# Batch norms with the features on partitions, and a rearranged passage between two graph layers

**Profile.** One profiled execution on the slowest core, in us unless ns is written; L12 is line 12 of the kernel. 1 busy time (PEld: TensorE's weight loads), 2 busy tenths in 40 slices (PEclk: granted clock), 3 DMA queues, 4 the chain that ended last, 5 costly groups with the idle time before them and its releaser, 6 DMA issues.

```text
span 5408.8 us, 123946 instructions
## 1 busy us (share of the span) xinstructions
PE 3943.0 (73%) x24114; PEld 2967.4 (55%) x24118; DVE 3725.9 (69%) x13435; ACT 2000.5 (37%) x6684; POOL 3791.5 (70%) x3352
## 2 busy tenths in 40 slices
PE   3666199995477777774777777777772788888884
PEld 3666188885355555553555555555552455555553
DVE  6888988888555555556655555555554799999896
ACT  1333022221111111112656656665662355555553
POOL 4666877772377777772888888888883577777771
PEclk6555555555555555556988888988886899999997
DMA  5777266662333333330344444444443455555551
GB/s 128 213 215 215 63 190 194 194 194 63 108 79 79 78 78 78 78 79 24 34 36 36 36 36 35 35 35 35 36 35 75 133 141 140 140 140 140 139 140 42
DMA packets 396081, 536.73 MB, mean 99 GB/s; under 512 B 86434, under 2 KB 273900, under 8 KB 396001
## 3 DMA queue, kind: packets, MB, share of 16 engines
q0 software_dynamic: 213152, 301.19, 29.5%
q1 hardware_dynamic: 134897, 125.62, 7.8%
q10 hardware_dynamic: 47952, 109.14, 6.8%
HBM read 408.63 MB, written 127.00 MB: 99 GB/s over the span
## 4 chain that ended last, share of the span: by engine, by line
POOL 21%; DMA 20%; issue 18%; PE 17%; DVE 13%; ACTq 5%; ACT 4%; SPq 1%; DVEq 1%; POOLq 0%
POOL ACCB L475 14%; DMA acc_dram<-GR,ARENA 13%; PE WIDE L633 7%; POOL acc_dram L484 5%; DMA ARENA<-p_dram,SRCI 4%; ACTq L345 3%; PE WIDE L742 2%; DVE ARENA L1054 2%; DVE T L1054 2%; POOL ARENA L501 2%; ACT ACCB L830 2%; PE WIDE L724 2%; DVE ARENA L1610 1%; PE WIDE L788 1%; ACTq L864 1%
## 5 line engine op out<-in xcount | busy, mean ns | idle before, releaser
L484 POOL DMA_INDIRECT acc_dram<-GR,ARENA x830 | 1283.2, 1546 | 348.8 <-ACT GR L830 223.5
L467 POOL DMA_INDIRECT GR<-h_dram,SRCI x830 | 869.1, 1047 | 337.1 <-issue 237.4
L501 POOL DMA_INDIRECT ARENA<-p_dram,SRCI x830 | 819.7, 988 | 302.3 <-issue 179.8
L475 POOL DMA_INDIRECT ACCB<-h_dram,SRCI x830 | 793.3, 956 | 275.6 <-issue 252.4
L671 PE MATMUL WIDE<-ACCB 128*128 128x128 f32 x1660 | 611.2, 487 | 284.9 <-DMA ACCB<-h_dram,SRCI 217.1
L830 ACT ACTIVATE ACCB<-WIDE (+2 forms) x1667 | 641.8, 385 | 386.3 <-PE WIDE L801 328.5
L742 PE MATMUL WIDE<-ACCB 128*128 128x128 f32 x3320 | 594.8, 309 | 234.6 <-issue 234.6
L742 PEld LDWEIGHTS WIDE<-ACCB 128*128 128x128 f32 x3320 | 539.4, 220 | 389.8 <-issue 282.5
L788 PE MATMUL WIDE<-W1es,GR 128*128 128x320 f32 x1660 | 627.7, 461 | 125.8 <-DVE ARENA L1054 108.3
L1518 DVE SCALAR_TENSOR_TENSOR ACCB<-WIDE,ARENA,ACCB 128x128 f32<-128x128 f32 x1660 | 567.8, 351 | 180.3 <-ACT ACCB L962 159.9
L1058 DVE TENSOR_SCALAR ACCB<-iotab,DLC 128x128 f32<-128x128 bf16 (+1 forms) x1665 | 420.5, 287 | 303.9 <-PE WIDE L671 303.2
(11 more groups left out here) (325 smaller groups left out, 6800.7 us busy)
## 6 DMA issues: line engine op xcount, KB each, us to landing
T<-pairs_dram ACTq DMA_DIRECT2D x167, 320.0 KB
g_dram<-GR SPq DMA_DIRECT2D x166, 320.0 KB
ACCB<-g_dram ACTq DMA_DIRECT2D x166, 320.0 KB
ARENA<-src_rows_dram SPq DMA_DIRECT2D x166, 160.0 KB, 3.1
GR<-h_dram,SRCI POOLq DMA_INDIRECT x830
ACCB<-h_dram,SRCI POOLq DMA_INDIRECT x830, 2.6
acc_dram<-GR,ARENA POOLq DMA_INDIRECT x830
GR<-in_attr SPq DMA_DIRECT2D x830, 16.0 KB
```

Source lines behind the costliest of these rows:

```text
L467: pool.indirect_dma_start(GR[:, q, :], None, h_dram[:, :], row_of(j)).then_inc(landed[q], 16)
L475: pool.indirect_dma_start(GX[:, q, :], None, h_dram[:, :], row_of(j)).then_inc(l1_landed[q], 16)
L484: pool.indirect_dma_start(acc_dram[q % NACC][:, :], bass.IndirectOffsetOnAxis(ap=SCI[:, j:j + 1], axis=0), GR[:, q, :], None, compute_op=A ...
L501: pool.indirect_dma_start(HC3[:, j % RING3, :], None, p_dram[:, :], bass.IndirectOffsetOnAxis(ap=SRCI[:, j:j + 1], axis=0)).then_inc(lande ...
```

**Starting point.**

| | before |
|---|---|
| median of 3 runs | 5404.62 us |
| profiled execution, its own time | 5410.65 us |
| its span | 5408.8 us |
| busy: TensorE, VectorE, ScalarE, GpSimd | 73%, 69%, 37%, 70% |
| mean granted TensorE clock | 0.724 |

**Task.**

```python
# layer 0 (GAT): a mean over nodes in each batch norm, a mean over features in the layer norm
out = segment_sum(h[src] * alpha, dst) + bias
out = bn(out, bn_gamma, bn_beta)                  # (z - z.mean(0)) * rsqrt(z.var(0) + EPS) * gamma + beta
out = ln(out, ln_gamma, ln_beta)
identity = bn(x @ res_W + res_b, bnres_gamma, bnres_beta)
x = layernorm(x + relu(out + identity))
# layer 1 (GCN) ...
# layer 2: messages summed by source node, scaled by deg_inv
x = layernorm(x + segment_sum(msg * alpha * norm, row))
# layer 3
h = gelu(layernorm(concat([x[row], edge_attr]) @ W1 + b1) * g1 + be1)
agg = segment_sum(h @ W2 + b2, col)
u = gelu(layernorm(concat([x, agg]) @ Wu + bu) * gu + beu)
x = layernorm(x + (u + x))
```

**Patch.** The residual product and its batch norm move to the start of the kernel: `res_W` is the stationary matrix and the turned x streams by in seven banks of 512 nodes, so features lie on partitions. The mean and variance over nodes then come from bn_stats on chunks of 125 nodes along a row, and scale and shift are columns, one number for each partition. The result is turned back, stored in DRAM and loaded again during layer 0's loop. The main batch norm is made the same way: the summed messages are scaled in three parts, turned, given the bias by ScalarE on the way out of PSUM, normed, and turned back; the layer norm reads them from PSUM. The shift of the layer norm is added into the residual's. Between layers 2 and 3 the weights of layer 3 are prepared before the sums are loaded, each accumulator is loaded when the last scatter into it has landed, the last of them is scaled and added in one pass, and p is multiplied by its gain and stored in five groups.

```diff
+            for k, name in enumerate(COLS):
+                sp.dma_start(COL[:, k:k + 1], vec[name].unsqueeze(1)).then_inc(ev("first_loaded"), 16)
...
+            store_nodes(res_dram, RES).then_inc(ev("res_stored"), 16)
...
+            pe.wait_ge(ev("first_loaded"), 16 * FIRST_LOADS)
+            for b, part, place in banks_of(XT):
+                pe.matmul(place, resWs[:, :], part, start=True, stop=True).then_inc(ev("bn_turned"), 1)
+            pe.wait_ge(ev("bn_copied"), NBANKS)
             project(ACC1B, W0s[:, :]).then_inc(ev("l0_h"), 1)
...
-            link(tt(T1H, T1H, SMN[:, 3, :, :].unsqueeze(3).broadcast_to(by_head), ALU.mult))
-            link(tt(T1, T1, over_tiles(V("bias")), ALU.add))
-            batch_norm(T1, T2, V("bn_g"), V("bn_b"))
-            layer_norm(T1, T1)
-            affine(T1, V("ln_g"), V("ln_b"))
-            v.wait_ge(ev("l0_res"), 1)
-            link(tt(H[:, :, :], NODES, over_tiles(V("res_b")), ALU.add))
-            batch_norm(H[:, :, :], T2, V("bnres_g"), V("bnres_b"))
-            link(tt(T1, T1, H[:, :, :], ALU.add))
+            for n, (lo, hi) in enumerate(THIRDS):
+                link(tt(T1H[:, lo:hi], T1H[:, lo:hi], SMN[:, 3, lo:hi, :].unsqueeze(3).broadcast_to([P, hi - lo, HEADS, HC]),
+                        ALU.mult))
+                made(f"gat_scaled{n}")
+            batch_norm_coefs(GATT, NBANKS, column("bn_g"), column("bn_b"))
+            for n, (lo, hi) in enumerate(HALVES):
+                link(batch_norm_part(GATT[:, lo:hi]))
+                made(f"gat_normed{n}")
+            layer_norm(T1, NODES, LN_SPLIT_PSUM, ev("gat_back"))
+            link(tt(T1, T1, over_tiles(V("ln_g")), ALU.mult))
+            v.wait_ge(ev("res_stored"), 32)
+            link(tt(T1, T1, T2, ALU.add))
...
+            def batch_norm_coefs(turned, copied, gain, shift):
+                for c in range(CHUNKS):
+                    v.wait_ge(ev("bn_copied"), copied + (c * CHUNK + CHUNK - 1) // 512 + 1)
+                    last = v.bn_stats(out=row_stats[:, c, :], in_=turned[:, c * CHUNK:(c + 1) * CHUNK])
+                link(last)
+                link(v.bn_aggr(out=mean_var[:, 0, :], in_=row_stats.rearrange("p t s -> p (t s)")))
...
+                inverse_deviation(1)
...
             for k, dst in enumerate([T1, T2, ACC1, ACC1B, H[:, :, :]]):
-                sp.dma_start(dst, acc_dram[k][0:NPAD, :].rearrange("(t p) f -> p t f", p=P)).then_inc(ev("acc_loaded"), 16)
-            sp.wait_ge(stage_done, STAGE["p_made"])
-            store_nodes(p_dram, PN).then_inc(ev("p_stored"), 16)
+                last_slot = SLOTS - NACC + k
+                sp.wait_ge(landed[last_slot % RING], before_l2 + ITER * 16)
+                sp.dma_start(dst, acc_dram[last_slot % RING % NACC][0:NPAD, :].rearrange("(t p) f -> p t f", p=P)
+                             ).then_inc(acc_landed[k], 16)
+            sp.wait_ge(ev("l3_rings_set"), 1)
+            for g in range(PGROUPS):
+                sp.wait_ge(ev("p_group_made"), g + 1)
+                tiles = slice(g * PGROUP, (g + 1) * PGROUP)
+                sp.dma_start(p_dram[g * PGROUP * P:(g + 1) * PGROUP * P, :].rearrange("(t p) f -> p t f", p=P), PN[:, tiles, :]
+                             ).then_inc(ev("p_stored"), 16)
...
-            v.wait_ge(ev("acc_loaded"), 16 * NACC)
-            for part in (T2, ACC1, ACC1B, H[:, :, :]):
-                link(tt(T1, T1, part, ALU.add))
-            link(tt(T1, T1, over_features(DIS[:, 1, :]), ALU.mult))
-            link(tt(X[:, :, :], X[:, :, :], T1, ALU.add))
-            layer_norm(X, X)
-            made("x3_made")
...
             made("l3_w1_ready")
+            v.wait_ge(acc_landed[0], 16)
+            for k, part in enumerate((T2, ACC1, ACC1B)):
+                v.wait_ge(acc_landed[k + 1], 16)
+                link(tt(T1, T1, part, ALU.add))
+            link(tt(T1, T1, over_features(DIS[:, 1, :]), ALU.mult))
+            link(tt(X[:, :, :], X[:, :, :], T1, ALU.add))
+            v.wait_ge(acc_landed[NACC - 1], 16)
+            for t in range(NT):
+                last = v.scalar_tensor_tensor(out=X[:, t, :], in0=H[:, t, :], scalar=DIS[:, 1, t:t + 1], in1=X[:, t, :],
+                                              op0=ALU.mult, op1=ALU.add)
+            link(last)
+            layer_norm(X, X)
+            made("x3_made")
...
             for t in range(NT):
                 v.wait_ge(ev("l3_p"), t + 1)
                 tt(PN[:, t, 0:EXT3], bank(t % 4, EXT3), B1[:, :], ALU.add).then_inc(ev("l3_p_copied"), 1)
-            for lo, hi in ((0, NT // 2), (NT // 2, NT)):
-                v.wait_ge(ev("l3_p_squared"), hi)
-                link(tt(PN[:, lo:hi, 0:HID], PN[:, lo:hi, 0:HID], G1[:, :].unsqueeze(1).broadcast_to([P, hi - lo, HID]), ALU.mult))
+                if t % PGROUP == 1 and t > PGROUP:
+                    p_gain(t // PGROUP - 1)
+            p_gain(PGROUPS - 1)
```

More of the change, by code:

```diff
@@ L62 @@
 BIG = 1e30
-LN_SPLIT, BN_SPLIT = 13, 15
+LN_SPLIT, LN_SPLIT_PSUM = 13, 12
 EXC = 3 * 2 * HEADS + 2
@@ L68 @@
 EPS = 1e-5
-STAGES = ["slots_made", "base_max", "att_made", "rows_made", "base_scale", "a_zeros", "edge_values",
-          "slot_max_made", "carries_made", "max_made", "ex_argument", "loop_argument", "x1_made", "h1_made",
+PGROUP = 5
+PGROUPS = NT // PGROUP
+assert PGROUPS * PGROUP == NT
+STAGES = ["slots_made", "base_max", "h0_copied", "att_made", "rows_made", "base_scale", "a_zeros", "edge_values",
+          "slot_max_made", "carries_made", "max_made", "ex_argument", "loop_argument", "gat_scaled0", "gat_scaled1", "gat_scaled2", "gat_normed0", "gat_normed1", "x1_made", "h1_made",
           "l1_ready", "scatter_rows_made", "l2_scaled", "l2_y_parts", "l2_coef_tail", "l2_mixes_done",
-          "x3_made", "l3_w1_centered", "l3_w1_ready", "p_made", "l3_ready", "u_normed", "out_made"]
+          "l3_w1_centered", "l3_w1_ready", "x3_made", "l3_ready", "u_normed", "out_made"]
 STAGE = {name: n + 1 for n, name in enumerate(STAGES)}
-VECS = ["att_src", "att_dst", "bias", "bn_g", "bn_b", "ln_g", "ln_b", "res_b", "bnres_g", "bnres_b",
-        "b_l1", "g_l1", "be_l1", "bu", "gu", "beu"]
+VECS = ["att_src", "att_dst", "ln_g", "b_l1", "g_l1", "be_l1", "bu", "gu", "beu"]
+COLS = ["bias", "bn_g", "bn_b", "ln_b", "res_b", "bnres_g", "bnres_b"]
+CHUNK = 125
+CHUNKS = N // CHUNK
+NBANKS = -(-NT * P // 512)
+HALVES = (0, 3 * 512), (3 * 512, NT * P)
+THIRDS = (0, 8), (8, 16), (16, NT)
+assert CHUNKS * CHUNK == N and D == P
 def gnn_stack(nc, x, src_t, dst_t, typ_t, attr_t, W0, resW, vec, W1T, bases, comps, alpha, W1x, W1e, b1, g1, be1,
@@ L94, in ev @@
             return events[name]
+        res_dram = nc.dram_tensor("res_dram", (NPAD, D), F32, kind="Internal").ap()
         h_dram = nc.dram_tensor("h_dram", (NPAD, D), F32, kind="Internal").ap()
@@ L128, in gnn_stack @@
         AS = carve(ARENA, 0, SPAD, 4)
+        REST_T = ARENA[:, 0:NT * P]
+        RES = carve(ARENA, NT * P, NT, D)
+        XT = ACCB[:, NT * D:2 * NT * D]
+        GATT = ACCB[:, 0:NT * P]
         ADAS = carve(ARENA, SPAD * 4, SPAD, 8)
@@ L190, in gnn_stack @@
         places = T12[0:1, 0:3 * SPAD].bitcast(I32).rearrange("p (k s) -> p k s", k=3)
-        W1XT = carve(T12, NT * D, 2, P)
-        B1T = carve(T12, NT * D + 2 * P, 2, P)
-        W1ET = carve(T12, NT * D + 4 * P, 2, EDIM)
+        l3r += 2 * MS * P
+        W1XT = carve(ARENA, l3r, 2, P)
+        B1T = carve(ARENA, l3r + 2 * P, 2, P)
+        W1ET = carve(ARENA, l3r + 4 * P, 2, EDIM)
+        W2T = carve(ARENA, l3r + 4 * P + 2 * EDIM, 2, D)
+        W2U = carve(ARENA, l3r + 6 * P + 2 * EDIM, 2, D)
+        assert l3r + 8 * P + 2 * EDIM <= l2r
         DLC = sb("DLC", [P, SPAD], BF16)
@@ L218, in gnn_stack @@
         B2U = sb("B2U", [P, D])
+        COL = sb("COL", [P, len(COLS)])
+        fcol = sb("fcol", [P, 3])
         W0s = sb("W0s", [P, D])
@@ L270, in V, with column, banks_of @@
             return VEC[:, VECS.index(name), :]
+        def column(name):
+            n = COLS.index(name)
+            return COL[:, n:n + 1]
+        def banks_of(tile):
+            return [(b, tile[:, b * 512:min((b + 1) * 512, NT * P)], WIDE[:, b * 512:min((b + 1) * 512, NT * P)])
+                    for b in range(NBANKS)]
         def over_tiles(v):
@@ L284, in gnn_stack @@
         var_ready, dev_ready = sem("var_ready"), sem("dev_ready")
-        bn_in, bn_sums = sem("bn_in"), sem("bn_sums")
-        WLOADS = 14 + len(VECS)
+        WLOADS = 12 + len(VECS)
+        FIRST_LOADS = 2 + len(COLS)
         class Chain:
@@ L324, in before_l1, with before_attr @@
             return ITER * 16 if q < RING else 0
+        acc_landed = attr_landed[0:NACC]
+        def before_attr(q):
+            return 16 if q % RING < NACC else 0
         before_l2 = before_l1(0) + laps(0) * 16
@@ L355, in _ @@
             sp.dma_start(jendi[0:1, 0, :], dst_t[:, P - 1:P].rearrange("t a -> a t")).then_inc(ev("ends_loaded"), 16)
+            sp.dma_start(resWs[:, :], resW).then_inc(ev("first_loaded"), 16)
```

(106 more changed lines are left out.)

27 lines of the change are left out of this document (8 added, 19 removed).

**Outcome.** New time over old: 0.984, so faster.

The changed kernel takes 5320.09 us (median of 4 runs, 5315.74 to 5322.81) beside 5404.72 us before (4 runs, 5401.33 to 5413.27), measured together: a ratio of 0.984, 95% interval 0.9823 to 0.9857, so 77 to 96 us less. The forecast was 5323 us.

What follows compares the result with a forecast made beforehand. Where the change acts, a serial string of VectorE instructions over all 25 node tiles was taken to bound the kernel. Gains of 57 and 32 us less a 7 us loss made 82 us, so 5323 us, range 5300 to 5348.

Steps and rivals of the forecast that it cites:

- Layer 0, 57 us forecast: Layer 0 to 1, message scaling to second layer norm's statistics: 93.0 us shrink to about 36 us, a gain of 57 us.
- 36 us of VectorE instructions: Layer 0's dense stage after the change: scaling, statistics, coefficients, turning back, normalising, gain, residual and ReLU, about 36 us.
- Layer 2 to 3, 32 us forecast: Passage from layer 2 to 3: 20 us from loads and passes, 7 us from weights, 5 us from the store.
- Loads begun per accumulator: Layer 2 to 3: loads begin 6 us earlier, an estimate, part of 20 us gained together with the single pass.
- a single pass of 7 us: Layer 2 to 3: one 7 us pass left behind the last load; with earlier loads 20 us go.
- The weights prepared earlier: Layer 2 to 3: preparing the weights in the idle time before gives about 7 us.
- The store of p in five parts: Layer 2 to 3: shortens the store's 15.4 us tail; all but 5 us is taken back.
- the gains between the additions and the projection behind p: Layer 2 to 3: woven gains and the projection take back all but 5 us of the split store's gain.
- The start, 7 us of loss forecast: Kernel start: residual product ahead of the first projection, partly hidden under weight loads, extra store ahead of next stores; 7 us lost.
- the new product: Kernel start: the residual product costs about what the first projection does, 8.8 us.
- The way to the other side, a lower clock in layer 3: Layer 3's loop: clock 0.9 after the shorter pause adds some 110 us, to about 5430 us; chance of slower 0.03.

**Why the prediction was right, and where its terms were off.**

The main cause is the shortened serial work of two dense stages between the edge loops. In layer 0 the time from the scaling of the messages to the second layer norm's statistics fell from 93.0 to 37.1 us, 55.9 us; in the passage from layer 2 to 3 the time from the issue of the last scatter to layer 3's first gather fell from 120.0 to 84.2 us, 35.9 us. Each holds alone: with only layer 0's part the kernel took 5354.1 us, with only the passage 5377.8 us, beside 5412.1 us before, and their ratios, 0.9895 and 0.9941, multiply to the 0.984 of the whole change. That these stages are serial and that time taken from them comes off the end was right; four terms of the sum were mis-sized, and the total came out close in part by luck.

**Layer 0, 57 us forecast: right** (55.9 us). The forecast counted 36 us of VectorE instructions behind the change; there are 37.1 us. Two sources were lumped together in it. With the residual's bias and batch norm left out of the old kernel, the stage took 61.0 us: 32.0 us are the move to the start, the other 23.9 us the new layout with the bias moved to ScalarE and the shift merged into the residual (a pass of 3.5 us each). The layout pays because a mean over nodes becomes a mean along a row: 25 statistics instructions in 4.85 us replace reductions, centred squares and products with ones, and a scale and shift that are one number for each partition need no pass with a second tensor. Over 3200 values that pass takes 1.08 + 1.15 us, against 3.49 us for each of the two passes that it replaces. The Trainium skill, VectorE: DVE Perf Modes, section "Mode 2×_2P — use both read ports for one tensor", says that a one-tensor operation between SBUF tiles can use the second read port and give two results per cycle even in fp32, while tensor_tensor cannot; the trace agrees that it is faster, 1.65 times over the whole instruction: 2.11 us for 3200 values in one tensor_scalar pass beside 3.49 us in tensor_tensor.

**Layer 2 to 3, 32 us forecast: 35.9 us, with three terms mis-sized.** Loads begun per accumulator were to give 6 us, and a single pass of 7 us behind the last of them 14 us more; together they gave 16.4 us, the other way round. The step that failed was to let the wait for the last load be the one that ends last. It is the fourth of the five loads: it lands at 4072.1 us, 21.9 us behind the issue of the last scatter, where the last load before landed 34.5 us behind it, 12.5 us less. Behind it stand its addition, the scaling and the addition to x (3.5 us each) and the pass of 6.7 us: 17.3 us instead of 21.2 us, only 3.9 us less. The fifth load is not waited for at all. The weights prepared earlier were to give 7 us and gave 6.7 us. The store of p in five parts was to give 5 us net and gave 12.8 us up to the first gather. The forecast let the gains between the additions and the projection behind p take the rest back; the projection does come behind p, but the gathers do not wait for it. With the store put back into one piece and nothing else, the first gather came 10.9 us later behind p's first product in the trace, and the loop's end 12.0 us later. What the projection holds back is the start of the edge parts, whose first addition is now 9.7 us behind the first gather instead of 3.2 us; and holding that back by two more passes, 7.0 us, lengthened the time from the first gather to the loop's end from 1096.4 to 1103.7 us. So the projection, though it took nothing back of this gain, leaves no slack: by these two traces a still earlier store should bring nothing, which no run tested.

**The start, 7 us of loss forecast: mis-sized; 1.9 us at the first gather, and nothing that can be told at the end of layer 0's loop.** The size of the new product was right (7.33 us where 8.8 us was said), but the step that failed was to leave 7 us of it and of the extra store on the path. In the kernel before, the first product waited 7.37 us for the last of all weights; the change loads first the two that this product and the residual product need, and most of the residual product runs in that wait. With the residual branch taken out, the first gather came only 3.2 us earlier than in the changed kernel; the totals of the two kernels do not tell such a difference apart. The store of the residual did not delay the next stores: they took 19.3 us in the chain, and 20.1 us before.

**The way to the other side, a lower clock in layer 3, did not come:** the granted clock there is 0.97 before and after. The rows are busy time by stretch, of before and then of the changed kernel (PE, PEld, DVE, ACT, POOL, clock, share of the DMA engines, GB/s):

```profile
4250.00:5408.00 1158.00, 949.74 (x3439) 601.94 (x3438) 1008.74 (x2758) 569.69 (x1694) 803.44 (x813) 0.97 0.48 129
```

```profile
4250.00:5316.00 1066.00, 870.81 (x3161) 551.95 (x3160) 925.98 (x2534) 525.83 (x1561) 730.02 (x740) 0.97 0.47 127
```

That the total came within 3 us is in part luck. The misses went both ways, but by the traces they do not cancel: 1 and 4 us too much for layer 0 and for the loads and passes, 8 and 5 us too little for the store and the start. The two profiled executions are 92.5 us apart, 10 us more than forecast. The medians are 84.6 us apart, since the profiled execution of the kernel before was 5.9 us above its median and that of the changed kernel 1.9 us below. The interval of the ratio, 77 to 96 us, holds both and the forecast's 82 us.

**What to carry to other kernels.**

Work that stands between two loops is priced instruction by instruction on the engine that strings it together, and such prices add: 36 us counted ahead, 37.1 us found. Before work is moved to the start, look at what the first product waits for there; a load that is needed early but issued late is room for it. Where a loop has two feeders, mark the first act of each: by the traces here, bringing one forward pays only until the other is the later one. Where several loads feed such a string, find the one whose wait ends last: here it was the fourth of five, and the work behind that one counted.

**What the runs showed of the hardware.**

TensorE's clock was higher for the first projection once the moved product ran just before it. Busy time by stretch from 34 to 43.3 us, before and then changed, in the columns as above:

```profile
34.00:43.30 9.30, 8.77 (x51) 8.59 (x51) 1.75 (x4) 0.00 (x0) 6.86 (x9) 0.64 0.77 86
```

```profile
34.00:43.30 9.30, 8.48 (x55) 6.54 (x54) 8.07 (x27) 4.50 (x7) 7.25 (x7) 0.99 0.45 86
```

Before, the first projection followed 7.37 us of idle time and ran at a granted clock of 0.64, a mean between the levels of 1.2 and 2.4 GHz; its 50 instructions took 8.75 us. Behind the residual product, with 0.81 us idle before it, the granted clock is 0.99, the 2.4 GHz level, and the same 50 took 5.85 us. They took 5.85 us in all four kernels with the residual product ahead of them, and 7.46 to 8.75 us in the four without it, where 2.9 to 14.3 us of idle time stood before them. Not all of this reaches the path: the projection ends at 43.9 us, and H is copied at 45.1 us, behind VectorE's own work. The Trainium skill, TensorE: Matmul & The Clock Gate, section "What's actually happening", says that the default state is throttled and that activity releases it; these two rows agree.

The same kernel before took 5404.7 us in one set of runs and 5412.1 and 5424.9 us in two others, on two different chips. That is more than the few microseconds at stake at the start and in layer 3's loop, so these were read from marks inside a trace.
